# Setup of a perceiver block: input rows loaded, normed, turned and projected two tiles at a time

**Profile.** The page is one execution under the profiler, slowest core; times in us unless marked ns, Lnnn a source line. Parts: engine busy times, 40 slices in busy tenths (PEclk is TensorE's granted clock), DMA queues, the critical chain, the costliest instruction groups (busy, mean ns, idle before and its releaser), DMA issues.

```text
span 502.3 us, 11370 instructions
## 1 busy us (share of the span) xinstructions
PE 462.2 (92%) x3582; PEld 315.1 (63%) x3582; DVE 294.4 (59%) x1041; ACT 203.7 (41%) x569; POOL 185.5 (37%) x288
## 2 busy tenths in 40 slices
PE   7899999999899899999999999798777999999991
PEld 6457766677677677677677666365453555555551
DVE  4453444667667667667667787878845444444440
ACT  1255554653653654654654645324131222222220
POOL 4111123343343343343343326344532434434422
PEclk9799999999999999999999999999768999999997
DMA  8601814111711511511511016123143555555531
GB/s 262 200 23 46 274 43 141 49 35 34 163 35 34 160 36 34 157 39 33 159 38 31 21 35 200 54 74 65 25 124 74 127 125 127 126 125 127 125 74 21
DMA packets 37233, 46.15 MB, mean 92 GB/s; under 512 B 7896, under 2 KB 29408, under 8 KB 37200
## 3 DMA queue, kind: packets, MB, share of 16 engines
q1 hardware_dynamic: 31936, 39.55, 26.2%
q0 software_dynamic: 4928, 6.05, 7.5%
q10 hardware_dynamic: 336, 0.14, 0.2%
HBM read 39.78 MB, written 6.03 MB: 91 GB/s over the span
## 4 chain that ended last, share of the span: by engine, by line
PE 70%; DVE 12%; issue 8%; POOL 4%; DMA 3%; ACT 1%; POOLq 1%; SPq 0%; DVEq 0%
PE bank L730 10%; PE bank L744 9%; PE bank L882 8%; PE bank L910 7%; PE bank L891 7%; PE bank L811 6%; PE bank L826 4%; PE bank L994 2%; PE bank L844 2%; PE bank L787 2%; DVE attT_bd L1548 2%; PE bank L901 2%; PE bank L984 1%; PE bank L933 1%; PE bank L1022 1%
## 5 line engine op out<-in xcount | busy, mean ns | idle before, releaser
L1416 DVE CUSTOM_DVE_ANT_0 work<-bank,mask_add 128x257 f32<-128x257 f32 x128 | 49.5, 423 | 65.7 <-PE bank L811 65.1
L1268 ACT ACTIVATE work<-work,s_min 128x257 f32<-128x257 f32 x128 | 64.1, 502 | 40.3 <-DVE s_min L1416 40.3
L730 PE MATMUL bank<-arena,wk 128*128 128x256 f32 x256 | 63.8, 392 | 0.5 <-DMA arena<-in_ctxT 0.5
L744 PE MATMUL bank<-wv,arena 128*128 128x256 f32 x256 | 60.6, 379 | 0.1
L581 POOL DMA_INDIRECT out<-work,ids x23 | 36.8, 1598 | 51.5 <-DVE work L1534 45.6
L744 PEld LDWEIGHTS bank<-wv,arena 128*128 128x128 f32 x256 | 48.6, 190 | 7.1 <-DMA wv<-in_wvT 0.5
L730 PEld LDWEIGHTS bank<-arena,wk 128*128 128x128 f32 x256 | 46.0, 189 | 10.6 <-issue 3.9
L910 PE MATMUL bank<-arena,work 128*128 x184 | 47.5, 404 | 2.3 <-ACT work L1199 2.3
L882 PE MATMUL bank<-arena,zeros 128*128 x92 | 46.6, 630 | 2.0 <-issue 0.3
L910 PEld LDWEIGHTS bank<-arena,work 128*128 128x128 f32 x184 | 36.7, 202 | 15.7 <-issue 11.4
L560 POOL TENSOR_TENSOR spread<-same_query,p_inv 128x128 f32<-128x128 f32 x32 | 12.8, 399 | 85.0 <-DVE p_inv L1425 84.8
(11 more groups left out here) (227 smaller groups left out, 805.0 us busy)
## 6 DMA issues: line engine op xcount, KB each, us to landing
qT<-expert_bias SPq DMA_DIRECT2D x23, 512.0 KB, 4.0
arena<-in_ctxT SPq DMA_DIRECT2D x32, 256.0 KB, 2.8
arena<-in_gate_w SPq DMA_DIRECT2D x8, 512.0 KB, 4.2
arena<-in_up_w SPq DMA_DIRECT2D x8, 512.0 KB, 5.7
arena<-in_down_w SPq DMA_DIRECT2D x8, 512.0 KB, 8.1
x_all<-in_x SPq DMA_DIRECT2D x2, 512.0 KB, 6.9
expert_x<-xn SPq DMA_DIRECT2D x8, 128.0 KB, 1.7
out<-y SPq DMA_DIRECT2D x8, 128.0 KB, 1.7
```

The costliest lines, as they stand in the source:

```text
L730: ins = mm(bank[0][:, oc * KM:(oc + 1) * KM], wk[:, c, oc * P:(oc + 1) * P], ctx_b[j][:, c, :], start=(c == 0), stop=(c == DC - 1))
L744: ins = mm(bank[1][:, kt * D:(kt + 1) * D], ctx_b[j][:, c, kt * P:(kt + 1) * P], wv[:, c, :], start=(c == 0), stop=(c == DC - 1))
L1268: a.activation(p_exp[i][:, g, :], s_m[g][:, :], ACT.Exp, bias=s_min[:, g:g + 1], scale=-1.0, accum_out=p_sum[i][:, g:g + 1]).then_inc(exp_ ...
L1416: w.tensor_tensor_reduce(out=s_m[g][:, :], in0=bank[2 + g % 2][:, 0:K], in1=mask_add[:, :], scale=1.0, scalar=BIG, op0=ALU.add, op1=ALU.mi ...
```

**Old kernel.**

| quantity | value |
|---|---|
| time, median of 3 runs | 504.35 us (501.99 to 504.4) |
| profiled execution, its own time | 504.1 us |
| profiled execution, span | 502.3 us |
| TensorE (PE) busy | 462.2 us, 92% |
| VectorE (DVE) busy | 294.4 us, 59% |
| ScalarE (ACT) busy | 203.7 us, 41% |
| GpSimd (POOL) busy | 185.5 us, 37% |
| mean granted TensorE clock | 0.97 |
| chain that ended last | PE 70%, DVE 12%, issue 8%, POOL 4%, DMA 3% |
| until the first scores, 0 to 28.17 us | PE busy 22.82 us, granted clock 0.88 |

**Task.**

```python
def _layernorm(x, axis=-1, eps=1e-05):
    m = jnp.mean(x, axis=axis, keepdims=True)
    v = jnp.var(x, axis=axis, keepdims=True)
    return (x - m) / jnp.sqrt(v + eps)

def _L0_xattn_ref(q, k, v, mask, wq, bq, wk, bk, wv, bv, wo, bo):
    q_s = _split_heads(q @ wq.T + bq)
    k_s = _split_heads(k @ wk.T + bk)
    v_s = _split_heads(v @ wv.T + bv)
    score = jnp.einsum('bhqd,bhkd->bhqk', q_s, k_s) * scale
    score = jnp.where(mask == 0, jnp.float32(-10000.0), score)
    attn = jax.nn.softmax(score, axis=-1)
    out = jnp.einsum('bhqk,bhkd->bhqd', attn, v_s)
    ...
    return out @ wo.T + bo

x = x + _L0_xattn_ref(_layernorm(x), ctx_1024, ctx_1024, mask, ...)   # 16 heads of 16
x = x + _L0_attn_ref(_layernorm(x), ...)                              # differential self-attention
x = x + _L0_ffn_ref(_layernorm(x), ...)                               # 8 experts, top 2
```

**Change tried.** The rows come in four loads of two tiles (`NPAIR = 4`); the loads stand between those of the weights: pair 0 ahead of the context tails, pair 1 behind them, pairs 2 and 3 behind `wq`. Statistics, power, norm, transposes, copies and query products go pair by pair, products of 256 rows into one bank for both halves of the output. On VectorE the mask work stands behind the first statistics, the tails' and the factor's between statistics and norms; on TensorE the product that spreads the mask's validity stands behind the tails and goes to another bank, and the bias product comes behind the first pair's transposes, ahead of the first query products. The wait for `bias_ready` moves from the first scores to the transposes of the last pair.

```diff
 LATE = 1
-NCH = TOK // 512
+NPAIR = T // 2
 MASKED = 10000.0
...
             sem(n) for n in ("small_in", "wq_in", "wk_in", "wv_in", "wo_in", "self_in", "tail_in"))
-        x_in = [sem(f"x_in{i}") for i in range(2)]
+        x_in = [sem(f"x_in{i}") for i in range(NPAIR)]
         cols_in, ones_ready = sem("cols_in"), sem("ones_ready")
...
             sp.dma_start(wv[:, :, :], halves(wvT)).then_inc(wv_in, 16)
+
+            def load_pair(i):
+                sp.dma_start(x_all[:, 2 * i:2 * i + 2, :],
+                             x.rearrange("(t p) d -> p t d", p=P)[:, 2 * i:2 * i + 2, :]).then_inc(x_in[i], 16)
+
+            load_pair(0)
             sp.dma_start(ctx_tail[:, :, :], halves(ctx_tailT)).then_inc(tail_in, 16)
-            for i in range(2):
-                sp.dma_start(x_all[:, i * T // 2:(i + 1) * T // 2, :],
-                             x.rearrange("(t p) d -> p t d", p=P)[:, i * T // 2:(i + 1) * T // 2, :]).then_inc(x_in[i], 16)
+            load_pair(1)
             sp.dma_start(wq[:, :, :], halves(wqT)).then_inc(wq_in, 16)
+            load_pair(2)
+            load_pair(3)
             sp.dma_start(wo[:, :, :], halves(woT)).then_inc(wo_in, 16)
...
 
-            for i in range(2):
-                some = slice(i * T // 2, (i + 1) * T // 2)
+            for i in range(NPAIR):
+                some = slice(2 * i, 2 * i + 2)
                 pool.wait_ge(var0_ready, i + 1)
...
             pool.wait_ge(bias_ready, 1)
-            pool.wait_ge(q0_evac, 2 * NCH)
+            pool.wait_ge(q0_evac, 2 * NPAIR)
 
...
             project(0, 0)
-            pe.wait_ge(consts_ready, 1)
-            pe.wait_ge(valid_diag_ready, 1)
-            mm(bank[4][:, 0:S], ones_rows[:, :], valid_diag[:, :], start=True, stop=True).then_inc(valid_ps, 1)
             pe.wait_ge(tail_in, 16)
...
             ins.then_inc(tails_ps, 1)
-
-            def turn_x(i):
+            pe.wait_ge(consts_ready, 1)
+            pe.wait_ge(valid_diag_ready, 1)
+            mm(bank[5][:, KM:KM + S], ones_rows[:, :], valid_diag[:, :], start=True, stop=True).then_inc(valid_ps, 1)
+
+            def turn_pair(i):
 
...
                                                   xn_all[:, t, c * P:(c + 1) * P], ident[:, :])
-                    ins.then_inc(xT0_ps, 1)
-
-            for n in range(NCH):
-                turn_x(2 * n)
-                turn_x(2 * n + 1)
-                if n == 0:
-                    pe.wait_ge(wq_in, 16)
-                    pe.wait_ge(q_factor_ready, 1)
-                    pe.wait_ge(tails_evac, 1)
-                pe.wait_ge(xT0_evac, 2 * (n + 1))
+                ins.then_inc(xT0_ps, 1)
+
+            def query_pair(i):
+
+                pe.wait_ge(xT0_evac, i + 1)
                 for oc in range(DC):
                     for c in range(DC):
-                        ins = mm(bank[4 + 2 * n + oc][:, :], wq[:, c, oc * P:(oc + 1) * P],
-                                 xnT_all[:, c, n * 512:(n + 1) * 512], start=(c == 0), stop=(c == DC - 1))
-                    ins.then_inc(q0_ps, 1)
-                if n == 0:
-                    pe.wait_ge(wo_in, 16)
-                    pe.wait_ge(cols_in, 16)
-                    for c in range(DC):
-                        ins = mm(bank[3][:, 0:D], cols[:, 2, c:c + 1].to_broadcast([P, P]), wo[:, c, :],
-                                 start=(c == 0), stop=(c == DC - 1))
-                    ins.then_inc(bias_ps, 1)
+                        ins = mm(bank[4 + i][:, oc * 2 * P:(oc + 1) * 2 * P], wq[:, c, oc * P:(oc + 1) * P],
+                                 xnT_all[:, c, i * 2 * P:(i + 1) * 2 * P], start=(c == 0), stop=(c == DC - 1))
+                ins.then_inc(q0_ps, 1)
+
+            turn_pair(0)
+            pe.wait_ge(wo_in, 16)
+            pe.wait_ge(cols_in, 16)
+            for c in range(DC):
+                ins = mm(bank[7][:, 0:D], cols[:, 2, c:c + 1].to_broadcast([P, P]), wo[:, c, :],
+                         start=(c == 0), stop=(c == DC - 1))
+            ins.then_inc(bias_ps, 1)
+            pe.wait_ge(wq_in, 16)
+            query_pair(0)
+            turn_pair(1)
+            turn_pair(2)
+            pe.wait_ge(q_factor_ready, 1)
+            pe.wait_ge(tails_evac, 1)
+            query_pair(1)
+            pe.wait_ge(bias_ready, 1)
+            turn_pair(3)
+            query_pair(2)
+            query_pair(3)
 
             def scores(t, j, c):
                 b = t * BT + j
                 i = j % 2
-                if first(b):
-                    pe.wait_ge(bias_ready, 1)
                 if c == 0:
...
                 if first(b):
-                    pe.wait_ge(q0_evac, 2 * NCH)
+                    pe.wait_ge(q0_evac, 2 * NPAIR)
                 if not first(b):
...
             act.dma_start(cols[:, :, :], columns).then_inc(cols_in, 16)
-            for i in range(T // 2):
-                act.wait_ge(xT0_ps, 2 * i + 2)
+            for i in range(NPAIR):
+                act.wait_ge(xT0_ps, i + 1)
                 a.copy(xnT_all[:, :, 2 * i * P:(2 * i + 2) * P].rearrange("p c (t k) -> p t c k", t=2),
...
             step(w.memset(chosen_sum[:, :], 0.0))
+
+            def stats_pair(i):
+
+                dve.wait_ge(x_in[i], 16)
+                for t in (2 * i, 2 * i + 1):
+                    ins = w.bn_stats(stats0[:, t, :], x_all[:, t, :])
+                step(ins)
+                for t in (2 * i, 2 * i + 1):
+                    ins = w.bn_aggr(mv0[:, t, :], stats0[:, t, :])
+                ins.then_inc(var0_ready, 1)
+
+            def norm_pair(i):
+
+                dve.wait_ge(rstd0_ready, i + 1)
+                for t in (2 * i, 2 * i + 1):
+                    w.tensor_scalar(xn_all[:, t, :], x_all[:, t, :], mv0[:, t, 0:1], rstd0[:, t:t + 1],
+                                    ALU.subtract, ALU.mult).then_inc(xn0_ready, 1)
+
+            def close_queries(i):
+
+                dve.wait_ge(q0_ps, i + 1)
+                for oc in range(DC):
+                    w.scalar_tensor_tensor(
+                        qT[:, oc, i * 2 * P:(i + 1) * 2 * P].rearrange("p (b q) -> p b q", q=S),
+                        bank[4 + i][:, oc * 2 * P:(oc + 1) * 2 * P].rearrange("p (b q) -> p b q", q=S),
+                        cols[:, 0, oc:oc + 1], q_factor[:, :].unsqueeze(1).to_broadcast([P, 2 * P // S, S]),
+                        ALU.add, ALU.mult).then_inc(q0_evac, 1)
+
+            stats_pair(0)
             dve.wait_ge(mask_in, 16 * GH)
...
                             ).then_inc(valid_diag_ready, 1)
-
-            def stats_half(i):
-
-                dve.wait_ge(x_in[i], 16)
-                for t in range(i * T // 2, (i + 1) * T // 2):
-                    ins = w.bn_stats(stats0[:, t, :], x_all[:, t, :])
-                step(ins)
-                for t in range(i * T // 2, (i + 1) * T // 2):
-                    ins = w.bn_aggr(mv0[:, t, :], stats0[:, t, :])
-                ins.then_inc(var0_ready, 1)
-
-            def norm_half(i):
-
-                dve.wait_ge(rstd0_ready, i + 1)
-                for t in range(i * T // 2, (i + 1) * T // 2):
-                    w.tensor_scalar(xn_all[:, t, :], x_all[:, t, :], mv0[:, t, 0:1], rstd0[:, t:t + 1],
-                                    ALU.subtract, ALU.mult).then_inc(xn0_ready, 1)
-
-            stats_half(0)
-            dve.wait_ge(valid_ps, 1)
-            w.tensor_scalar(q_factor[:, :], bank[4][:, 0:S], -QSCALE, None, ALU.mult).then_inc(q_factor_ready, 1)
-            stats_half(1)
-            norm_half(0)
+            stats_pair(1)
+            norm_pair(0)
+            stats_pair(2)
             dve.wait_ge(cols_in, 16)
             dve.wait_ge(tails_ps, 1)
+            dve.wait_ge(valid_ps, 1)
             for oc in range(DC):
                 w.tensor_scalar(k_tail[:, oc, :], bank[5][:, oc * B:(oc + 1) * B], cols[:, 1, oc:oc + 1], None,
                                       ALU.add)
             w.tensor_copy(v_tail[:, :, :], bank[5][:, DC * B:2 * DC * B].rearrange("p (c b) -> p c b", c=DC)
                           ).then_inc(tails_evac, 1)
-            norm_half(1)
+            w.tensor_scalar(q_factor[:, :], bank[5][:, KM:KM + S], -QSCALE, None, ALU.mult).then_inc(q_factor_ready, 1)
+            norm_pair(1)
+            stats_pair(3)
+            norm_pair(2)
+            dve.wait_ge(small_in, 16 * 3)
+            dve.wait_ge(bias_ps, 1)
+            w.tensor_tensor(bo_b[:, :], bo_b[:, :], bank[7][:, 0:D], ALU.add).then_inc(bias_ready, 1)
             dve.wait_ge(q_factor_ready, 1)
-            for n in range(NCH):
-                for oc in range(DC):
-                    dve.wait_ge(q0_ps, 2 * n + oc + 1)
-                    w.scalar_tensor_tensor(
-                        qT[:, oc, n * 512:(n + 1) * 512].rearrange("p (b q) -> p b q", q=S),
-                        bank[4 + 2 * n + oc][:, :].rearrange("p (b q) -> p b q", q=S), cols[:, 0, oc:oc + 1],
-                        q_factor[:, :].unsqueeze(1).to_broadcast([P, 512 // S, S]), ALU.add, ALU.mult
```

(9 more changed lines are left out.)

**Effect.** Run time went down by 0.99%.

| quantity | before | changed |
|---|---|---|
| time, median | 503.83 us (501.99 to 504.4, 4 runs) | 498.24 us (496.48 to 499.91, 4 runs) |
| ratio, 95% interval | | 0.9901 (0.988 to 0.9921) |
| profiled execution, time and span | 504.1 us, 502.3 us | 499.91 us, 498.2 us |
| TensorE busy | 462.2 us, 92% | 462.7 us, 93% |
| first scores begin at | 28.17 us | 23.48 us |

What follows compares the result with a forecast made beforehand. TensorE's setup work was taken to bound the stretch from 13.30 us to the first scores; gains of 1.9, 2.7, 0.6 and about 1 us, less 0.3, gave 5.9 us, taken as 5.4: 499.0 us, range 496.3 to 502.3.

Steps and rivals of the forecast that it cites:

- The clock: First half's setup on TensorE: clock kept at 2.4 GHz, gaining 2.7 us on query products and 0.6 us on transposes.
- The filled gaps: TensorE ahead of the two query product groups: holes of 0.8 and 0.7 us filled with other work, about 1 us.
- a longer last query close: End of the query products, ahead of the first scores: a loss of 0.3 us, subtracted from the gains.
- The earlier start: First transposes on TensorE: from 13.30 to 11.4 us, gain 1.9 us, with some 0.4 us idle ahead instead of 2.18.
- the norm of before wait for GpSimd's power: VectorE's norm in the kernel before: waited for statistics of four tiles (1.41 us) and for GpSimd's power (1.05 us).
- the later stages shift whole: Everything after the first scores: untouched, so the 5.9 us by which those scores come earlier carries through whole.
- The rival time, 506 us: Setup: short waits keep TensorE at 1.2 GHz through all four products, first scores 1.6 us later; no separate chance given.

**Why the prediction came out as it did.**

The prediction was 499.0 us; the changed kernel took 498.24 us against 503.83 us, a ratio of 0.9901 (0.988 to 0.9921), or about 5.0 us. The main cause is that TensorE no longer stands idle in the setup: held back idle for 2.15 us ahead of the first transposes, the changed kernel lost the whole gain (503.3 us), and held back nearly as long but computing it kept two thirds (499.9 us). In the profiled executions the first scores come 4.69 us earlier (23.48 against 28.17 us), and that splits into 2.95 us of clock, 1.54 us of filled gaps and 0.20 us of an earlier start. A second trace of the kernel before has its first scores at 26.96 us; against it the gain is 3.48 us, with 2.75 us of clock, the same 1.54 us of gaps and a start that is 0.81 us later. The total of the prediction was right; its terms were not all, and a start that hardly came earlier was in part made up for by larger gaps, which is luck.

**The clock: in the traces the mechanism was right, the size nearly.** Forecast were 3.3 us: 2.7 us on the first half's query products and 0.6 us on the transposes, because an idle of 2.18 us stood ahead of the fall to 1.2 GHz. Before, it was 14.87 us from the first transposes to the first scores (14.67 us in a second trace); with the old order (all work half by half) and that idle filled by seven extra products it was 11.92 us in the traced execution. The difference is 2.95 us: 2.69 us on the products (3.67 instead of 6.36 us) and 0.26 us on the transposes (1.39 instead of 1.65 us), for which 0.6 us was too much. In the changed kernel, TensorE held back idle for 2.15 us was at the low clock again up to the first pair's products (2.53 us), and held back nearly as long but mostly computing it was not (1.97 us). The Trainium skill (TensorE: Matmul & The Clock Gate, "What's actually happening") has the low clock as the default state that activity releases; these pairs of traces agree, as the granted clock was low behind an idle of 2.18 or 2.15 us and at 1.00 where extra products filled that place. For the medians of the old order the 2.95 us is not shown (see what stays open).

**The filled gaps: under-sized.** Forecast was about 1.0 us, less 0.3 us for a longer last query close. At full clock the old order needed 11.92 us from transposes to scores and the new one 10.38 us: 1.54 us. The idles of 0.77 and 0.73 us behind the two halves' transposes are gone and one of 0.33 us is left, which makes 1.17 us; most of the rest is that the first transposes no longer run at the pace of VectorE's norms. The prediction put 1.5 us of idle at about 1 us without a reason. The bias product and the neighbouring pairs' transposes run in those places; with the bias product put back alone, 0.77 us of idle returned and the stretch grew to 11.35 us. The longer close cost 0.1 us: the first scores are masked 0.90 us after they begin, against 0.82 us before.

**The earlier start: the step that failed.** The first transposes were to come 1.9 us earlier, at 11.4 us, after an idle of 0.4 us. VectorE did its part: the first pair was normed from 10.65 us on, 2.2 us earlier. (The prediction had the norm of before wait for GpSimd's power; that had ended at 12.60 us, and what the norm stood behind until 12.95 us was the second half's statistics on VectorE.) But the transposes came at 13.10 us, 0.20 us earlier than before, since TensorE itself was late: in the profiled execution its first projections ran at 1.2 GHz and took 3.75 us instead of 1.97 us, and the eight products behind them 2.65 us instead of 1.99 us. That execution was the slowest of its four, so others may have come earlier. The sum took TensorE's own work from one trace as fixed and asked only when its operands came. In an execution with the projections at full clock (bias product put back, the same up to that point) the transposes started at 11.66 us, 1.6 us earlier than before, near the forecast. The kernel before has room for most of such a late rise of the clock in its idle of 2.18 us (this is argued from the lengths; no trace has both); the changed kernel, whose chain is TensorE without a break from 4.94 us until well behind its first transposes, pays for it in full.

**Split load or pair-by-pair work.** With only the two old loads put back, the changed kernel took 499.84 us, ratio 0.9917 (0.9895 to 0.9939), not told apart from the changed kernel's. The first statistics started at 8.72 instead of 7.47 us and the first scores came 0.8 us later, held against a trace of the changed kernel whose TensorE came late.

**After the setup.** The prediction had the later stages shift whole. From the first scores to the first expert products the changed kernel needed 0.5 us less (284.3 against 284.8 us; so it is in all five traces of the new order against six of the old, and the cause is open), the experts 1.1 us more (190.4 against 189.3 us). So 4.69 us became 4.1 us in the spans of the two profiled executions. That later stages shift whole holds only to about a microsecond: over eleven traces the expert stage, the same code in all, took 188.7 to 194.0 us.

**The rival time, 506 us,** asked for the clock to stay low through all four pairs' products. In the five traces with pair-by-pair work it was low in two between the first transposes and the first scores, both with an idle ahead, and in none beyond the first pair's products.

**What stays open.** With the old order, filling the first idle alone gave 0.17% in the median (interval up to 1.0002), and filling all three nothing (503.89 against 503.75 us), although all traces of these kernels show full clock in the stretch and first scores 2.6 to 4.1 us earlier than in the first trace of the kernel before (1.3 to 2.9 us earlier than in the second). Nor did the clock fall in most executions without a trace, as far as the mean granted clock of each tells: on average it was 0.974 with the first idle filled against 0.969 before, and 0.975 with all filled against 0.970. So in the old order keeping the clock did not by itself bring its 2.95 us into the time. With one more product at the very start the filled kernel was 0.4% faster than the kernel before (interval 0.993 to 0.9988). Extra products hold the transposes back (they start at 13.80 and 14.00 us in two traces, against 13.30 and 12.29 us before), and one execution spent 4.7 us more in the expert stage than the first trace of the kernel before; whether that stage is longer in these kernels as a rule was not settled. The split above is therefore a reading of the traced executions. For the medians the new order alone shows that idle costs more than the same hold spent computing, 3.4 us in the held-back pair, of which the setup accounts for 1.9 us in their traces.

**What to carry to other kernels.**

An idle of one to two microseconds on TensorE costs itself and can be followed by the low clock: here 2.95 us more behind an idle of 2.18 us, in the traces. Real work moved into the idles gave 1%; extra products in their place gave 0.2% or nothing. A clock that stays up in a trace is not yet a gain in the median. Ask of a start that is moved forward whether the engine that is to use it will be there: its own time can differ between executions, by 1.8 us for the same eight instructions here. Where a change removes an idle, it may also remove what hid such differences; that its executions then differ more is not shown here (four of the changed kernel lie between 496.5 and 499.9 us, and 22 of the kernel before between 501.3 and 505.7 us).

**What the runs showed of the hardware.**

- The clock came up at different times in different executions of the same first instructions: eight instructions of the first projections took 1.96 to 1.97 us in six traces, 2.37, 2.55, 3.12, 3.25 and 3.75 us in the others. The Trainium skill (TensorE: Matmul & The Clock Gate, "What's actually happening") says that the number of slow products at the start varies from run to run; the traces agree.
- The granted clock was recorded as 1.00 during those slow projections. At a kernel's start the durations are the better evidence.
- The clock also fell without an unbroken idle of 2 us. Ahead of such falls the traces show small products and short idles: 1.03 us of idle, eight transposes of 1.76 us and 0.77 us of idle in the second trace of the kernel before; 0.54 and 0.77 us of idle around one small product with the old loads. It did not fall behind 1.07 us of idle that followed 1.83 us of extra products, nor with 0.51 and 0.77 us of idle around the first transposes in the trace with the bias product put back.
- The same load of the first rows, at the same place in the queue, let the first statistics begin at 9.33 us in one trace of the kernel before and at 8.32 us in the other; with the first idle filled it was 8.19 us.
